# Box attention rebuilt: log-size features as products of waves, box sums spread by TensorE, another order of loads and steps, steps unrolled

**Trace summary.** How to read it: one execution, slowest core, us unless ns; L and a number is a source line. 1 busy time by engine, 2 the same in 40 slices (tenths; PEclk the granted TensorE clock), 3 DMA queues, 4 the chain that set the end, 5 groups by cost and what they waited for, 6 DMA issues and landing times.

```text
span 2866.4 us, 62509 instructions
## 1 busy us (share of the span) xinstructions
PE 2482.8 (87%) x25648; PEld 1701.9 (59%) x25648; DVE 1903.6 (66%) x2616; ACT 1696.1 (59%) x2094; POOL 1046.1 (36%) x625
## 2 busy tenths in 40 slices
PE   1999979995868799656899999999999999999986
PEld 1888857774546555443566666565566566666653
DVE  5899841114468333436788878878888888887872
ACT  1455443342333211226788888888888888888873
POOL 0000000000000000005766766766666666676660
PEclk8999989997888799767999999999999999999998
DMA  5000020000200000000000100100000010000000
GB/s 187 1 0 0 0 62 7 1 0 0 69 1 0 1 1 0 0 0 16 2 2 2 33 9 2 33 9 2 2 33 9 2 33 9 2 2 2 1 5 12
DMA packets 34027, 39.34 MB, mean 14 GB/s; under 512 B 7932, under 2 KB 28944, under 8 KB 32784
## 3 DMA queue, kind: packets, MB, share of 16 engines
q1 hardware_dynamic: 33088, 36.10, 4.0%
q10 hardware_dynamic: 720, 0.10, 0.0%
HBM read 35.15 MB, written 1.05 MB: 13 GB/s over the span
## 4 chain that ended last, share of the span: by engine, by line
POOL 28%; issue 24%; PE 1%; POOLq 0%; ACT 0%; DVE 0%
POOL lt_rotated L1282 14%; POOL lt_scaled L1288 7%; POOL lt_p L1304 6%; POOL lt_xs L1296 1%; PE lt_psC L1205 1%; PE lt_psC L1213 0%; POOLq L1287 0%; PE lt_psC L1177 0%; ACT lt_gl L1352 0%; DVE lt_hT L1458 0%; POOLq L1281 0%; POOLq L1075 0%; PE lt_psC L1222 0%; DVE x_rows L1519 0%; DVE lt_end L1474 0%
## 5 line engine op out<-in xcount | busy, mean ns | idle before, releaser
L1288 POOL TENSOR_TENSOR lt_scaled<-lt_rotated,lt_norms 128x1024 f32<-128x1024 f32 x192 | 371.4, 1955 | 336.8 <-ACT lt_norms L1346 336.8
L1282 POOL TENSOR_TENSOR lt_rotated<-lt_straight,lt_crossed 128x1024 f32<-128x1024 f32 x192 | 451.2, 2370 | 35.3 <-DVE lt_crossed L1442 35.2
L605 POOL COPY na_kv_u<-ctxT_sb 128x512 f32 (+1 forms) x8 | 4.9, 614 | 602.7 <-SPq L596 557.4
L1304 POOL TENSOR_TENSOR lt_p<-lt_p,lt_rsum 128x1024 f32<-128x1024 f32 x96 | 182.6, 1902 | 111.5 <-DVE lt_rsum L1499 111.4
L1448 DVE TENSOR_REDUCE lt_norm_sums<-lt_squares 128x32 f32<-128x2048 f32 x96 | 218.5, 2276 | 0.0
L1747 DVE SCALAR_TENSOR_TENSOR x_rows<-psY,route_weights,x_rows 128x128 f32 (+1 forms) x256 | 72.1, 344 | 214.6 <-PE psY L1703 214.1
L1728 ACT ACTIVATE hT<-psH,w_l_b 128x512 f32<-128x512 f32 x160 | 109.7, 687 | 167.8 <-PE psH L1693 167.0
L1116 PE MATMUL lt_psA<-bank,lt_xs 128*128 128x512 f32 x384 | 193.8, 628 | 4.6 <-POOL lt_xs L1296 3.3
L1485 DVE TENSOR_REDUCE lt_rmax<-lt_psD 128x16 f32<-128x1024 f32 x96 | 117.6, 1225 | 107.2 <-PE lt_psD L467 107.2
L1132 PE MATMUL lt_psD<-bank,lt_xs 128*128 128x512 f32 x384 | 180.6, 593 | 2.4 <-DVE lt_p L1488 2.4
L1116 PE MATMUL lt_psB<-bank,lt_xs 128*128 128x512 f32 x384 | 181.3, 594 | 0.4 <-issue 0.4
(11 more groups left out here) (287 smaller groups left out, 5968.8 us busy)
## 6 DMA issues: line engine op xcount, KB each, us to landing
bank<-in_L_Wqkv SPq DMA_DIRECT2D x6, 1536.0 KB, 8.5
l_bj<-in_boxes_row SPq DMA_DIRECT2D x1, 4096.0 KB, 11.9
bank<-in_L_Wo SPq DMA_DIRECT2D x6, 512.0 KB, 10.2
bank<-in_L_ffn_w SPq DMA_DIRECT2D x1, 2048.0 KB
lt_w<-in_L_W SPq DMA_DIRECT2D x6, 341.0 KB
w_l_W<-in_L_ffn_W SPq DMA_DIRECT2D x3, 512.0 KB, 6.3
ctxT_sb<-in_ctxT SPq DMA_DIRECT2D x1, 1024.0 KB, 8.5
w_l_w<-in_L_ffn_W SPq DMA_DIRECT2D x2, 512.0 KB
```

The lines of the kernel that those rows point to most:

```text
L1282: nc.gpsimd.tensor_tensor(rotated[:, which, :], straight[:, which, :], crossed[:, which, :], ALU.add).then_inc(sig("qk_rotated").sem, 1)
L1288: nc.gpsimd.tensor_tensor(v3(scaled[:, which, :], H), v3(rotated[:, which, :], H), cols(norms[:, which * H:(which + 1) * H]), ALU.mult).th ...
L1304: nc.gpsimd.tensor_tensor(v3(p[:], H), v3(p[:], H), cols(rsum[:]), ALU.mult).then_inc(sig("p_ready").sem, 1)
```

**Timings so far.**

| what | value |
|---|---|
| median time, and the range of its runs | 2867.72 us (2867.57 to 2869.39) |
| the profiled execution's own time | 2868.24 us |
| its span | 2866.4 us |
| mean granted TensorE clock | 0.94 |
| busy over the whole span | PE 87%, DVE 66%, ACT 59%, POOL 36% |
| layer norm ahead of the pipeline begins on DVE | 25.75 us |
| its last copy of xnT ends, first matmul of the pipeline begins | 41.78 us, 42.43 us |
| last addition into x_rows of the box attention | 387.45 us |
| window 200 to 221 us, inside the loop | PE busy 19.44 us, DVE 19.68, ACT 11.68, POOL 0.29; granted clock 1.00 |
| window 60 to 80 us, first unit of the pipeline | PE busy 12.06 us; granted clock 0.65 |

**Reference program.**

```python
def box_relational_embedding(boxes):            # boxes: (32, 64, 4)
    x_min, y_min, x_max, y_max = jnp.split(boxes, 4, axis=-1)
    cx = (x_min + x_max) * 0.5
    cy = (y_min + y_max) * 0.5
    w = x_max - x_min + 1.0
    h = y_max - y_min + 1.0
    delta_x = jnp.log(jnp.clip(jnp.abs((cx - jnp.swapaxes(cx, 1, 2)) / w), 0.001, None))
    delta_y = jnp.log(jnp.clip(jnp.abs((cy - jnp.swapaxes(cy, 1, 2)) / h), 0.001, None))
    delta_w = jnp.log(w / jnp.swapaxes(w, 1, 2))
    delta_h = jnp.log(h / jnp.swapaxes(h, 1, 2))
    pos = jnp.stack([delta_x, delta_y, delta_w, delta_h], axis=-1)
    mul = 100.0 * pos                            # one frequency
    return jnp.concatenate([jnp.sin(mul), jnp.cos(mul)], axis=-1)   # (32, 64, 64, 8)

def L0_xattn(queries, keys, values, boxes, Wq, bq, Wk, bk, Wv, bv, Wo, bo, Wg, bg):
    emb = box_relational_embedding(boxes)
    g = jax.nn.relu(jnp.einsum('bnmd,hd->bhnm', emb, Wg) + bg[None, :, None, None])
    q = (queries @ Wq.T + bq)                    # 16 heads of 64, k and v likewise
    ...
    a = jnp.einsum('bhqd,bhkd->bhqk', q, k) / jnp.sqrt(64.0)
    mn = jax.nn.softmax(jnp.log(jnp.clip(g, 1e-06, None)) + a, axis=-1)
    out = jnp.einsum('bhqk,bhkd->bqhd', mn, v).reshape(b, nq, 1024)
    return out @ Wo.T + bo

x = x + L0_xattn(_layernorm(x), ctx_1024, ctx_1024, fside_BxSx4_0, ...)
x = x + L0_ffn(_layernorm(x), ...)
...
```

**Change tried.** The logarithm of a size ratio is a difference of a query's and a key's own term, so sine and cosine of it are sums of products of sines and cosines of each. The new kernel computes these waves once for all units ahead of the pipeline (`box_features`), and the product of a query's wave (with the gate's weight) and a key's wave is one matmul over 64 rows for each pair of heads. In the units only the two distance features are left. The sums of box ends that the distances need on all 128 partitions come from two rows, spread by matmuls with a matrix of ones, in place of a broadcast load of 4 x 2048 numbers to each partition. Loads stand in three groups: boxes and constants, then x and the context and key weights beside `box_features`, then the other weights beside the layer norm. The pipeline is unrolled, the copy of the context by GpSimd is gone, and the feature products of a unit move into the step before, in two halves on either side of the transposes; on VectorE the work on angles goes to the end of a step and a unit further ahead, and ScalarE's order follows.

```diff
...
+def box_loads(k, t):
+
+    nc, d, load = k.nc, k.dram, loader(k)
+    with nc.Block() as block:
+
+        @block.sync
+        def _(sp):
+            load(sp, "boxes", t["rows"][:], d["box_rows"])
+            load(sp, "boxes", t["ends"][:], d["box_ends"])
+            for half in range(2):
+                load(sp, "boxes", t["bi"][half * S:half * S + S], d["boxes_col"])
+            for half in range(2):
+                rows = slice(half * S, half * S + S)
+                load(sp, "boxes", t["wg_near"][rows], d["L0_wg_near"][half].partition_broadcast(S))
+                load(sp, "boxes", t["bg"][rows], d["L0_bg"][half].partition_broadcast(S))
+
+        @block.scalar
+        def _(act):
+            for n, tile in (("pick", t["pick"]), ("size_phase", t["size_phase"]), ("phase", k.phase), ("eye2", k.eye2),
+                            ("ident", k.ident), ("eps", k.eps)):
+                load(act, "consts", tile[:], d[n])
+            load(act, "consts", t["own_seq"][:], d["own_seq"])
+            load(act, "consts", t["wg_size"][:], d["L0_wg_size"])
+            load(act, "consts", k.down[:], d["down"].partition_broadcast(P))
+
+        @block.gpsimd
+        def _(pool):
+
+            for signal in k.signals.values():
+                pool.sem_inc(signal.sem, 1)
+
+        @block.vector
+        def _(dve):
+            for n in ("boxes", "consts"):
+                dve.wait_ge(k.loaded[n].sem, k.loaded[n].count)
+
+    Signal.constants = k.loaded["consts"]
+
+
+def weight_loads(k, t, sp):
+
+    load, d = loader(k), k.dram
+    for n in ("wq", "bq"):
+        load(sp, "l0q", t[n][:], d["L0_" + n])
+    load(sp, "l0v", t["wv"][:], d["L0_wv"])
+    load(sp, "l0o", t["bo"][:], d["L0_bo"].partition_broadcast(P))
+    load(sp, "l0o", t["wo"][:], d["L0_wo"].rearrange("(h p) n -> p h n", p=P))
+    load(sp, "l0v", t["bv"][:], d["L0_bv"].partition_broadcast(P))
+
+
+def box_features(k, t, ps):
+    nc, sig = k.nc, k.sig
+    near, sizes = t["near"], t["sizes"]
+    with ExitStack() as ctx:
+        sb = lambda n, shape: k.sb(ctx, "bf_" + n, shape)
+        sums = sb("sums", [2, T])
+        logs, turns, angles, waves = sb("logs", [P, P]), sb("turns", [P, 2, P]), sb("angles", [P, 2, P]), sb("waves", [P, 2, P])
+        own, other = sb("own", [P, 2, 8, S]), sb("other", [P, 2, 8, S])
+        flat = lambda a: a[:].rearrange("p w j -> p (w j)")
+        count = [0]
+        with nc.Block() as block:
+
+            @block.sync
+            def _(sp):
+                load, d = loader(k), k.dram
+                load(sp, "x", k.x[:], d["x"].rearrange("(t p) d -> p t d", p=P))
+                load(sp, "l0k", k.ctxT[:], d["ctxT"])
+                for n in ("wk", "bk"):
+                    load(sp, "l0k", t[n][:], d["L0_" + n])
+
+            @block.vector
+            def _(dve):
+                def then(ins):
+                    ins.then_inc(sig("box_step").sem, 1)
+                    count[0] += 1
+                    dve.wait_ge(*sig("box_step").got(count[0]))
+
+                ends = t["ends"]
+                then(nc.vector.tensor_tensor(logs[:], ends[:, 1, :], ends[:, 0, :], ALU.subtract))
+                nc.vector.tensor_scalar(logs[:], logs[:], 1.0, None, ALU.add).then_inc(sig("sizes_ready").sem, 1)
+                nc.vector.tensor_tensor(sums[:], t["rows"][:, 0, :], t["rows"][:, 1, :], ALU.add).then_inc(
+                    sig("sums_ready").sem, 1)
+                lo, hi = (t["bi"][:, :, c:c + 2].rearrange("p b c -> p c b") for c in (0, 2))
+                nc.vector.tensor_tensor(t["sum_i"][:], lo, hi, ALU.add)
+                then(nc.vector.tensor_tensor(t["half_inv"][:], hi, lo, ALU.subtract))
+                then(nc.vector.tensor_scalar(t["half_inv"][:], t["half_inv"][:], 1.0, None, ALU.add))
+                then(nc.vector.reciprocal(t["half_inv"][:], t["half_inv"][:]))
+                then(nc.vector.tensor_scalar(t["half_inv"][:], t["half_inv"][:], 0.5, None, ALU.mult))
+                dve.wait_ge(*sig("size_logs").got(1))
+                phases = t["size_phase"]
+                for w in range(2):
+                    last = nc.vector.tensor_scalar(turns[:, w, :], logs[:], 100.0 / TWO_PI, phases[:, w, 1:2], ALU.mult,
+                                                   ALU.add)
+                then(last)
+                then(nc.vector.tensor_scalar(angles[:], logs[:].unsqueeze(1).to_broadcast([P, 2, P]), 100.0, None, ALU.mult))
+                then(nc.vector.tensor_scalar(flat(turns), flat(turns), MAGIC, MAGIC, ALU.add, ALU.subtract))
+                then(nc.vector.scalar_tensor_tensor(flat(angles), flat(turns), -COARSE, flat(angles), ALU.mult, ALU.add))
+                then(nc.vector.scalar_tensor_tensor(flat(angles), flat(turns), -FINE, flat(angles), ALU.mult, ALU.add))
+                for w in range(2):
+                    last = nc.vector.tensor_scalar(angles[:, w, :], angles[:, w, :], phases[:, w, 0:1], 3.1415925,
+                                                   ALU.add, ALU.min)
+                then(last)
+                nc.vector.tensor_scalar(flat(angles), flat(angles), -3.1415925, None, ALU.max).then_inc(
+                    sig("size_angles").sem, 1)
+                nc.vector.tensor_tensor(t["spread"][:].rearrange("p c h i -> p (c h) i"),
+                                        t["wg_near"][:].unsqueeze(2).to_broadcast([P, 2 * H, S]),
+                                        k.eye2[:].unsqueeze(1).to_broadcast([P, 2 * H, S]), ALU.mult).then_inc(
+                                            sig("spread_ready").sem, 1)
+                dve.wait_ge(*sig("size_waves").got(1))
+                nc.vector.tensor_tensor(t["waves_j"][:], waves[:, 0, :].rearrange("p (g j) -> p g j", g=2).unsqueeze(
+                    2).to_broadcast([P, 2, 16, S]), t["own_seq"][:].unsqueeze(1).unsqueeze(3).to_broadcast([P, 2, 16, S]),
+                    ALU.mult).then_inc(sig("spread_ready").sem, 1)
+                for w, to in ((0, own), (1, other)):
+                    last = nc.vector.tensor_tensor(
+                        to[:], waves[:, w, :].rearrange("p (g j) -> p g j", g=2).unsqueeze(2).to_broadcast([P, 2, 8, S]),
+                        t["wg_size"][:, w, :].unsqueeze(1).unsqueeze(3).to_broadcast([P, 2, 8, S]), ALU.mult)
+                then(last)
+                nc.vector.tensor_tensor(sizes[:], own[:], other[:], ALU.add).then_inc(sig("spread_ready").sem, 1)
+                dve.wait_ge(*sig("spread_ready").got(3))
+                dve.wait_ge(*sig("near_ready").got(8))
+
+            @block.scalar
+            def _(act):
+                act.wait_ge(*sig("sizes_ready").got(1))
+                nc.scalar.activation(logs[:], logs[:], ACT.Ln).then_inc(sig("size_logs").sem, 1)
+                for n in range(8):
+                    act.wait_ge(*sig("sums_spread").got(n + 1))
+                    c, at = n % 2, n // 2 * GRP
+                    nc.scalar.copy(near[:, c, at:at + GRP], ps[n // 2][:, c * GRP:(c + 1) * GRP]).then_inc(
+                        sig("near_ready").sem, 1)
+                    if n == 3:
+                        act.wait_ge(*sig("size_angles").got(1))
+                        nc.scalar.activation(waves[:], angles[:], ACT.Sin).then_inc(sig("size_waves").sem, 1)
+
+            @block.tensor
+            def _(pe):
+                pe.wait_ge(*sig("sums_ready").got(1))
+                pe.wait_ge(k.loaded["consts"].sem, k.loaded["consts"].count)
+                for n in range(8):
+                    c, at = n % 2, n // 2 * GRP
+                    nc.tensor.matmul(ps[n // 2][:, c * GRP:(c + 1) * GRP], t["pick"][:, c, :], sums[:, at:at + GRP],
+                                     start=True, stop=True).then_inc(sig("sums_spread").sem, 1)
+
+    k.counted(box_step=count[0], sizes_ready=1, sums_ready=1, size_logs=1, size_angles=1, size_waves=1,
+              spread_ready=3, sums_spread=8, near_ready=8)
+
+
 def box_attention(k, early):
...
-    COMPARE, REDUCE = 9, 6
+    COMPARE, REDUCE = 4, 6
...
+        near_j = sb("near", [P, 2, T])
+        sum_i, half_inv = (sb(n, [P, 2, B]) for n in ("sum_i", "half_inv"))
+        spread = sb("spread", [P, 2, H, S])
+        waves_j, sizes = sb("waves_j", [P, 2, 16, S]), sb("sizes", [P, 2, 8, S])
         qT, kT, v, g, p, pT, oT = (sb(n, [P, 1024]) for n in ("qT", "kT", "v", "g", "p", "pT", "oT"))
         rmax, rsum = sb("rmax", [P, H]), sb("rsum", [P, H])
+        logs, turns, angles, feats = (sb(n, [P, 2, P]) for n in ("logs", "turns", "angles", "feats"))
+        with ExitStack() as first:
+            psF = [k.ps(first, f"bf_ps{n}", [P, 1024]) for n in range(4)]
+            t = dict(wq=wq, wk=wk, wv=wv, wo=wo, bq=bq, bk=bk, bg=bg, bv=bv, bo=bo, near=near_j, sum_i=sum_i,
+                     half_inv=half_inv, spread=spread, waves_j=waves_j, sizes=sizes)
+            for n, shape in (("rows", [2, 2, T]), ("ends", [P, 2, P]), ("bi", [P, B, 4]), ("wg_near", [P, 2 * H]),
```

(215 more changed lines are left out.)

92 lines of the change are left out of this document (13 added, 79 removed).

**Predicted.** TensorE and VectorE were both taken as nearly full, with TensorE the limit after the change. From 2867.7 us, 48 in the loop and 11 at the start came off, giving 2809; 2 for gaps made 2811 us, range 2797 to 2828.

**Effect.** Run time went down by 0.58%.

| | before | after |
|---|---|---|
| median time, range | 2867.94 us (2867.57 to 2869.39) | 2852.12 us (2849.48 to 2852.68) |
| ratio after / before, 95% interval | | 0.9942 (0.9925 to 0.9959) |
| span of the profiled execution | 2866.4 us | 2850.5 us |
| TensorE matmuls busy over the span | 2482.8 us | 2517.2 us |
| VectorE busy over the span | 1903.6 us | 1840.9 us |

The kernel is 0.6% faster, 16 us, where 57 were forecast. TensorE has fewer matmuls and yet is busy 34 us longer.

What follows compares the result with a forecast made beforehand.

Steps and rivals of the forecast that it cites:

- The step that failed: Feature products in the loop: 16 of 64 matmuls go, 1.8 us less a unit, if 64-row matmuls cost as much as others.
- strongest counter-case: Unrolled instructions and alternating 64- and 128-row matmuls cost TensorE over 3.5 us a unit, features lengthen start by 10; about 2875 us.
- mode and dependency gaps: Allowance of 2 us for the whole kernel, added to the sum of 2809 us.
- VectorE's part: In the loop, no 1.75 us reciprocal or four narrow operations, angle work at half width: 4.5 us less, about 14 a unit.
- The order and the slack: Feature products split around the transposes cover TensorE's waits for keys and output copy; ScalarE has slack; unit 16.4 us.
- its sum of 2809 us: Whole kernel: 2867.7 - 48 (loop) - 11 (start) = 2809 us.
- The start: Ahead of the pipeline: first loads end near 9 us instead of 25; first feature products near 57 us, 11 us earlier.
- about where it did: Layer norm's start unchanged: earlier loads offset by new features costing VectorE about 16 us in series.
- the low clock of the first units stays: At the pipeline's start, TensorE's low clock in the first units was taken as unchanged; no separate size given.
- -48: Loop term: 3.2 us less a unit over the 15 intervals between units, 48 us.

**Why the forecast of 2811 us was wrong.**

**The main cause.** In the loop TensorE is the limit after the change, and each change between a matmul over 128 rows and one over 64 rows costs it 0.19 us at the full clock. The new kernel alternates two 128-row matmuls (the distances) and one 64-row matmul (the sizes) for each of eight pairs of heads, 16 changes a unit where the old kernel had one; the last step into the scores, whose matmuls have the shape 64 x 64, is counted in both. A unit takes 19.10 us; with the size matmuls over 128 rows of which half hold zeros it takes 16.24 us, and the kernel 2804.31 us in place of 2852.12. With the 64-row matmuls kept, but two together, the unit takes 17.79 us and the kernel 2830.44 us. With four together it takes 16.77 us and the kernel 2810.29 us, though that order loses part of the distance products. With the reverse, eight matmuls of the old kernel cut to 64 rows and none added (which leaves out half of one feature's sum), the unit goes from 19.57 to 22.47 us and the kernel to 2924.11 us. The Trainium skill, TensorEngine Tiling (Array Packing), section "Tiling Modes", states: "Changing tiling mode (not just tile) drains the TensorE". The traces agree that a change costs time, here 0.19 us; they do not show what the engine does in it.

**The step that failed.** The forecast took the feature products of a unit to fall by a quarter, from 7.31 to 5.5 us, "if the matmuls over 64 rows cost as much as the others". They took 8.25 us. That mis-sized a unit by 19.10 - 16.4 = 2.7 us, over 15 intervals 40.5 us, and the forecast missed by 2852.1 - 2811 = 41 us. It named the alternation of 64- and 128-row matmuls only in its strongest counter-case, at over 3.5 us a unit together with the unrolled form; the sum itself held 2 us for the whole kernel, for "mode and dependency gaps". The cost measured was 15 x 0.19 = 2.9 us a unit.

**VectorE's part was right.** The forecast said 4.5 us less, about 14 us a unit; it fell from 18.31 to 13.89 us. It bought little, because both engines were near the unit's length before (18.00 and 18.31 of 19.56 us), so that the slower of the two after, TensorE at 19.01 us, sets the time. The gain in the loop is 0.47 us a unit, 6 us over the 13 steady intervals, and it is not even from work taken away: TensorE's old idle time, 1.6 us a unit for the output copy and the keys, was closed by the new order, and 1.0 us more busy time took most of that.

**The order and the slack were right.** The split of the feature products around the transposes was to cover TensorE's waits; it is busy 19.01 of 19.10 us. With the changes gone, the unit was 16.24 us against the 16.4 that the forecast took, and the kernel 2804.31 us against its sum of 2809 us.

**The start came out close, and part of it was given back.** The forecast had the first feature products about 11 us earlier, in spite of the features computed ahead; they start 12.3 us earlier, at 55.66 in place of 67.94 us. The first block of loads ended at 9.2 us, as forecast. The features ahead of the pipeline took VectorE 18.2 us (9.19 to 27.37 us) where 16 were forecast, and the layer norm began at 27.91 in place of 25.75 us, where "about where it did" was forecast. The stretch from there to the first feature products shrank by 14.4 us, from 42.19 to 27.75 us. But "the low clock of the first units stays" was wrong: it lasts longer. The windows of the kernel after, from its first feature products on (stretch, length, busy time and instructions of TensorE's matmuls, its weight loads, VectorE, ScalarE and GpSimd, then the granted clock):

```profile
55.00:65.00 10.00, 9.34 (x31) 7.13 (x31) 4.33 (x12) 1.14 (x4) 0.00 (x0) 0.50 0.59 163
65.00:75.00 10.00, 10.00 (x94) 8.54 (x94) 2.23 (x2) 4.22 (x8) 0.00 (x0) 0.50 0.00 1
75.00:85.00 10.00, 10.00 (x64) 7.95 (x62) 8.47 (x12) 4.11 (x8) 0.00 (x0) 0.98 0.01 2
```

The first two windows of the kernel with the size matmuls over 128 rows, and the last 2 us of the first of them:

```profile
55.00:65.00 10.00, 8.03 (x64) 7.94 (x68) 5.65 (x13) 1.31 (x5) 0.00 (x0) 0.67 0.74 208
65.00:75.00 10.00, 9.29 (x122) 7.91 (x112) 7.87 (x8) 7.26 (x13) 0.00 (x0) 1.00 0.01 2
...
63.00:65.00 2.00, 2.00 (x33) 1.88 (x35) 0.00 (x0) 0.46 (x3) 0.00 (x0) 1.00 0.02 3
```

In the kernel after, TensorE stays at half clock (0.50, 1.2 GHz) for some 20 us of uninterrupted matmuls; with the changes gone the clock is back at 1.00 by 63 us. The first unit's feature products took 14.96 us in the one and 64.72 - 56.97 = 7.75 us in the other. Against the old kernel's 10.28 us, that gave 4.7 of the 12.3 us back.

**The sum, from the two traces.** Start -12.3 us; first feature products +4.7; from the first unit's scores to the last unit's -8.8 (of the 15 intervals between them the first takes 17.88 us in place of 21.57, so -3.7; the 13 behind it take 19.10 in place of 19.57 us, -6.0 together; the last takes 18.74 in place of 17.78, +1.0); from there to the last addition +1.6, where the last output projection ran at the low clock, 3.68 us in place of 2.05; behind the box attention -1.2 (15.9 of span less 14.7). Together -16 us of span. The cause of the last item is open. Of the 41 us that the forecast missed, 39 lie between the first scores and the last, where it had -48 and the traces show -8.8; the other terms miss by a few us each and nearly cancel.

**What to carry to other kernels.**

Here float32 matmuls of 128 columns that contract over 64 rows were not cheaper than those over 128 (eight records in 1.08 us against sixteen in 1.88 where each kind stood together), and dearer by a change of shape on each side when they stood alone between 128-row ones. In such a case fill the other rows with zeros, or let them stand together. The half-empty operand cost one 1.8 us memset in an idle stretch and 1.2 us more of VectorE here, and took the kernel from 2852.1 to 2804.3 us. When two engines are both close to the length of a loop, cost every matmul of the new inner order from a row of the same shape in the same neighbourhood: the pace read from a uniform run of matmuls did not hold for the mixed one.

**What the runs showed of the hardware that was not expected.**

- A change between matmul shapes costs 0.19 us at the full clock, in a count from 3 to 15 changes a unit, in two pipelines. At half clock a stretch of four and two records took 59.38 - 57.50 = 1.88 us with two changes (first fence, kernel after) and 59.66 - 58.38 = 1.28 us without (second fence, size matmuls over 128 rows), so 0.30 us a change.

```profile
57.50 1.22 PE L420 MATMUL l_psA<-l_feats,l_spread 128*128 128x128 f32 x4
58.65 0.79 PE L423 MATMUL l_psA<-l_waves_j,l_sizes 64*128 64x128 f32 x2
59.38 1.22 PE L420 MATMUL l_psA<-l_feats,l_spread 128*128 128x128 f32 x4
```

```profile
58.38 1.06 PE L425 MATMUL l_psA<-l_feats,l_spread 128*128 128x128 f32 x4
59.23 0.63 PE L427 MATMUL l_psA<-l_waves_j,l_sizes 128*128 128x128 f32 x2
59.66 1.06 PE L425 MATMUL l_psA<-l_feats,l_spread 128*128 128x128 f32 x4
```

- TensorE's clock rose much later in the kernels with 9 and 16 changes a unit than in those with 1 and 4, although the profile shows the engine busy without a gap. Counted from the first feature product of the pipeline, by rows of 2 us each and in one profile of each kernel, the granted clock was at 0.50 for about 20 us with 16 changes a unit, 15 with 9, 4 with 4 and 5 with 1; in the old pipeline it was over 22 us with the 64-row products (16 changes) against 6 as it was (1 change). The Trainium skill, TensorE: Matmul & The Clock Gate, section "Part 1: The HAM clock gate (the "warmup" mystery)", says that the default state is throttled and that activity releases it. In the kernel after TensorE was busy 10.00 of 10.00 us from 65 to 75 us and the granted clock was 0.50 throughout, so the busy time of the profile does not tell when the clock rises. Why it rose later is not shown: no run held the changes fixed and varied anything else.
- The unrolled pipeline, some 470 TensorE instructions a unit, ran its projections and scores at the lengths of the looped one (1.16 and 2.05 us for the same groups).
